# Weighted sums by key in one walk, the last key's sum handed to the next tile by ScalarE in two halves

### What does this kernel compute?

```python
# L2: e, h_src per edge; dst is the key
e_sum = jnp.zeros((n, h_), x.dtype).at[dst].add(e)
alpha = e / (e_sum[dst] + 1e-10)
msg = h_src * alpha[:, :, None]
out = jnp.zeros((n, h_, d_), x.dtype).at[dst].add(msg).reshape(n, h_ * d_)
...
# L3: src is the key
denom = jax.ops.segment_sum(e, src, num_segments=n)
alpha = e / denom[src]
out = jax.ops.segment_sum(alpha[:, :, None] * vs, src, num_segments=n)
x = _layernorm(x + out.reshape(n, Fv))
```

### What does the change do?

Both phases use a new class. ScalarE copies partition 0 of the last tile's sums from PSUM into slot 0 of the next tile's values, half by half (256 columns), and then the weights' sum; each half has its own PSUM bank and semaphore. The values are scaled into a ring of four tiles instead of in place. The first pass, `pick`, `earlier` and the DRAM tables are gone; the ring of sums in PSUM has two places where it had four, and the last layer's scatter is issued seven steps behind the gather where it was eight.

```diff
+class ChainedSums:
+    HALF = D // 2
+    def __init__(self, nc, f, s, order, values, weights):
+        self.nc, self.s, self.order, self.values, self.weights = nc, s, order, values, weights
+        self.key_out = f.sb("key_out", [P, SLOTS])
+        self.v, self.sel = f.sb("v", [P, 4, D]), f.sb("sel", [P, 4, P])
+        self.ps_r = [f.psum(f"r{b}", [P, 2 * D]) for b in range(2)]
+        self.ps_z = [f.psum(f"z{b}", [P, 512]) for b in range(2)]
+        self.keys_loaded, self.v_done, self.sel_ready = f.sem("keys_loaded"), f.sem("v_done"), f.sem("sel_ready")
+        self.summed = [f.sem(f"summed{h}") for h in range(2)]
+        self.carried = [f.sem(f"carried{h}") for h in range(2)]
+        self.summed_z, self.carried_z = f.sem("summed_z"), f.sem("carried_z")
+    def sum_half(self, t, h):
+        return self.ps_r[t.slot(2)][:, h * D:h * D + self.HALF]
+    def sum_heads(self, t):
+        return self.ps_r[t.slot(2)][:].rearrange("p (b n) -> p b n", b=2)[:, :, 0:self.HALF].rearrange("p b (h d) -> p b h d", d=DH)
+    def half(self, h):
+        return slice(h * self.HALF, h * self.HALF + self.HALF)
+    def load_keys(self, sp):
+        sp.dma_start(self.key_out[:], self.order.key_out.partition_broadcast(P)).then_inc(self.keys_loaded, 16)
+    def scale(self, dve, t):
+        if t.reuses(4):
+            dve.wait_ge(self.summed[1], t.m - 3)
+        self.nc.vector.tensor_tensor(
+            self.v[:, t.slot(4), :].rearrange("p (h d) -> p h d", d=DH), self.values[:, bass.ts(t.m, D)].rearrange("p (h d) -> p h d", d=DH),
+            self.weights[:, bass.ts(t.m, H)].unsqueeze(2).to_broadcast([P, H, DH]), ALU.mult).then_inc(self.v_done, 1)
+    def select(self, dve, t):
+        if t.reuses(4):
+            dve.wait_ge(self.summed_z, t.m - 3)
+        self.nc.vector.tensor_scalar(self.sel[:, t.slot(4), :], self.key_out[:, bass.ts(t.m, P)], self.order.key_in_col[:, bass.ds(t.m, 1)],
+                                     None, ALU.is_equal).then_inc(self.sel_ready, 1)
+    def carry(self, act, t):
+        r, before = t.slot(4), t.back(1)
+        act.wait_ge(self.v_done, t.m + 1)
+        for h in range(2):
+            act.wait_ge(self.summed[h], t.m)
+            self.nc.scalar.activation(self.v[0:1, r, self.half(h)], self.sum_half(before, h)[0:1, :], ACT.Copy).then_inc(self.carried[h], 1)
+        act.wait_ge(self.summed_z, t.m)
+        self.nc.scalar.activation(self.weights[0:1, bass.ts(t.m, H)], self.ps_z[before.slot(2)][0:1, 0:H], ACT.Copy).then_inc(self.carried_z, 1)
+    def sums(self, pe, t, divided, inverted):
+        r, first = t.slot(4), t.known() and t.m == 0
+        pe.wait_ge(self.sel_ready, t.m + 1)
+        pe.wait_ge(self.v_done, t.m + 1)
+        if t.reuses(2):
+            pe.wait_ge(divided[0], divided[1](t.m - 1))
+        for h in range(2):
+            if not first:
+                pe.wait_ge(self.carried[h], t.m)
+            pe.matmul(self.sum_half(t, h), self.sel[:, r, :], self.v[:, r, self.half(h)], start=True, stop=True).then_inc(self.summed[h], 1)
+        if not first:
+            pe.wait_ge(self.carried_z, t.m)
+        if t.reuses(2):
+            pe.wait_ge(inverted[0], inverted[1](t.m - 1))
+        pe.matmul(self.ps_z[t.slot(2)][:, 0:H], self.sel[:, r, :], self.weights[:, bass.ts(t.m, H)], start=True, stop=True).then_inc(self.summed_z, 1)
 def weighted_sums(nc, s, order, name, values, weights, small=0.0):
     with phase(nc, name) as f:
...
+        sums = ChainedSums(nc, f, s, order, values, weights)
         blank = f.sb("blank", [P, D])
...
+        a, rz = f.sb("a", [P, 4, D]), f.sb("rz", [P, 4, 2 * H])
+        blank_ready, blank_stored, a_steps = f.sem("blank_ready"), f.sem("blank_stored"), f.sem("a_steps")
         stored = [f.sem(f"stored{b}") for b in range(4)]
         AS = 2 if small == 0.0 else 3
         @f.block.sync
         def _(sp):
...
+            sums.load_keys(sp)
             sp.wait_ge(blank_ready, 1)
             sp.dma_start(s.edge_out[SLOTS:SLOTS + P, :], blank[:]).then_inc(blank_stored, 16)
...
             def step(t):
                 t = t.back(4)
...
         @f.block.vector
         def _(dve):
...
             nc.vector.memset(blank[:], 0.0).then_inc(blank_ready, 1)
...
             asteps = Steps(dve, a_steps, AS)
...
+            def step(t):
+                now, t = t, t.back(2)
+                if now.exists(ET):
+                    sums.scale(dve, now)
+                    if now.known() and now.m == 0:
+                        dve.wait_ge(sums.keys_loaded, 16)
+                    sums.select(dve, now)
                 if t.exists(ET):
...
                     r = t.slot(4)
                     st = asteps.tile(t.m)
...
+                    z = sums.ps_z[t.slot(2)][:, 0:H]
+                    dve.wait_ge(sums.summed_z, t.m + 1)
+                    if not (t.known() and t.m == ET - 1):
+                        dve.wait_ge(sums.carried_z, t.m + 1)
                     if small:
                         st(nc.vector.tensor_scalar(rz[:, r, H:2 * H], z, small, None, ALU.add))
                         z = rz[:, r, H:2 * H]
...
+                    st(nc.vector.reciprocal(rz[:, r, 0:H], z))
                     if t.reuses(4):
                         dve.wait_ge(stored[r], 16 * t.turn(4))
+                    if not (t.known() and t.m == ET - 1):
+                        for h in range(2):
+                            dve.wait_ge(sums.carried[h], t.m + 1)
                     st.last(nc.vector.tensor_tensor(
...
+                        a[:, r, :].rearrange("p (b h d) -> p b h d", b=2, d=DH), sums.sum_heads(t),
+                        rz[:, r, 0:H].rearrange("p (b h) -> p b h", b=2).unsqueeze(3).to_broadcast([P, 2, H // 2, DH]), ALU.mult))
+            tiles(dve, ET, 2, step, peeled=2)
         @f.block.scalar
         def _(act):
...
+            def step(t):
+                if not (t.known() and t.m == 0):
+                    sums.carry(act, t)
+            tiles(act, ET, 0, step)
         @f.block.tensor
         def _(pe):
...
+            def step(t):
+                sums.sums(pe, t, (a_steps, lambda n: AS * n), (a_steps, lambda n: AS * n))
+            tiles(pe, ET, 0, step)
 def weighted_rows(nc, s, order, name, values, weights, table, out):
...
     with phase(nc, name) as f:
         U = 8
...
+        sums = ChainedSums(nc, f, s, order, values, weights)
+        a, rz = f.sb("a", [P, 2, D]), f.sb("rz", [P, 4, H])
         xk, y, z = f.sb("xk", [P, 8, D]), f.sb("y", [P, 4, D]), f.sb("z", [P, 4, D])
         norm = Norm(nc, f, s, "n", 4)
...
+        rz_done, a_done, y_done, z_done = (f.sem(n) for n in ("rz_done", "a_done", "y_done", "z_done"))
         gathered = [f.sem(f"gathered{b}") for b in range(8)]
         scattered = [f.sem(f"scattered{b}") for b in range(4)]
         @f.block.sync
         def _(sp):
...
+            sums.load_keys(sp)
         @f.block.gpsimd
         def _(pool):
             def step(t):
...
+                t8 = t.back(7)
                 if t.exists(ET):
                     r = t.slot(8)
                     if t.reuses(8):
...
                     gather(nc, t, order.key_idx, table, xk[:, r, :], gathered[r])
                 if t8.exists(ET):
                     scatter_rows(nc, pool, t8, order.final_idx, z, z_done, out, scattered)
...
+            unrolled(ET, 7, step, U)
             for b in range(4):
                 pool.wait_ge(scattered[b], 16 * (ET // 4))
         @f.block.vector
         def _(dve):
...
+            def step(t):
                 t2, t3, t4 = (t.back(k) for k in (2, 3, 4))
+                if t.exists(ET):
+                    sums.scale(dve, t)
+                    if t.known() and t.m == 0:
+                        dve.wait_ge(sums.keys_loaded, 16)
+                    sums.select(dve, t)
                 if t2.exists(ET):
...
+                    dve.wait_ge(sums.summed_z, t2.m + 1)
+                    if not (t2.known() and t2.m == ET - 1):
+                        dve.wait_ge(sums.carried_z, t2.m + 1)
+                    nc.vector.reciprocal(rz[:, t2.slot(4), :], sums.ps_z[t2.slot(2)][:, 0:H]).then_inc(rz_done, 1)
                 if t3.exists(ET):
                     dve.wait_ge(y_done, t3.m + 1)
                     norm.chunk(dve, t3, y[:, t3.slot(4), :])
                 if t2.exists(ET):
                     r = t2.slot(4)
                     dve.wait_ge(rz_done, t2.m + 1)
+                    if not (t2.known() and t2.m == ET - 1):
+                        for h in range(2):
+                            dve.wait_ge(sums.carried[h], t2.m + 1)
                     nc.vector.tensor_tensor(
...
+                        a[:, t2.slot(2), :].rearrange("p (b h d) -> p b h d", b=2, d=DH), sums.sum_heads(t2),
+                        rz[:, r, :].rearrange("p (b h) -> p b h", b=2).unsqueeze(3).to_broadcast([P, 2, H // 2, DH]), ALU.mult).then_inc(a_done, 1)
                 if t4.exists(ET):
                     norm.invert(dve, t4)
                 if t3.exists(ET):
...
```

(135 more changed lines are left out.)

### What did one profiled run look like?

One profiled execution on the slowest core, in us unless ns is written; L12 is line 12 of the kernel. 1 busy time (PEld: TensorE's weight loads), 2 busy tenths in 40 slices (PEclk: granted clock), 3 DMA queues, 4 the chain that ended last, 5 costly groups with the idle time before them and its releaser, 6 DMA issues. The chain is left out here.

```text
span 2873.7 us, 42177 instructions
## 1 busy us (share of the span) xinstructions
PE 2314.4 (81%) x10820; PEld 1718.9 (60%) x10820; DVE 1857.3 (65%) x4864; ACT 1135.0 (39%) x2425; POOL 1221.9 (43%) x1032
## 2 busy tenths in 40 slices
PE   3319959997999996978888858996766669999775
PEld 3207748885888874756566638982422258888432
DVE  7837858996222225549999974556799942222577
ACT  0003328896222222326666662330077742222123
POOL 1754516764222210008877754530199922222136
PEclk9659979998999997989888878998899979999876
DMA  1133446775222212125444433321599941122225
GB/s 46 39 115 105 123 139 197 244 245 189 59 59 58 58 31 85 62 102 164 158 147 147 149 109 114 108 73 45 210 337 362 361 151 57 57 58 58 75 90 175
DMA packets 173826, 370.96 MB, mean 129 GB/s; under 512 B 37632, under 2 KB 39394, under 8 KB 172980
## 3 DMA queue, kind: packets, MB, share of 16 engines
q1 hardware_dynamic: 123188, 212.53, 21.3%
q0 software_dynamic: 50560, 157.58, 18.3%
HBM read 242.58 MB, written 127.52 MB: 129 GB/s over the span
## 5 line engine op out<-in xcount | busy, mean ns | idle before, releaser
L584 POOL DMA_INDIRECT qkv_xo<-x_d,other_idx x80 | 75.6, 945 | 533.5 <-PE qkv_ps_tk L573 505.5
L1329 DVE TENSOR_TENSOR qkv_prod<-qkv_ps_k,qkv_q 128x512 f32<-128x512 f32 x80 | 55.3, 692 | 314.2 <-PE qkv_ps_k L566 314.2
L584 POOL DMA_INDIRECT ffn_g<-edge_out_d,place x80 | 96.2, 1203 | 269.2 <-DMA ffn_b2n<-in_ln_b 248.8
L1369 ACT ACTIVATE values<-qkv_ps_v 128x512 f32 (+1 forms) x80 | 47.8, 597 | 392.9 <-PE qkv_ps_v L566 392.9
L584 POOL DMA_INDIRECT res_g<-edge_out_d,place x80 | 111.4, 1393 | 167.0 <-DMA res_shift<-in_gat_b 151.3
L1318 DVE TENSOR_TENSOR qkv_x_o_lo<-qkv_ps_to,qkv_x_o_hi 128x512 fp32r<-128x512 f32 x80 | 55.3, 691 | 178.1 <-ACT qkv_x_o_hi L1357 178.1
L1557 PE MATMUL res_ps_y<-res_x,packed 128*128 128x512 f32 x160 | 90.3, 646 | 84.5 <-DMA res_g<-edge_out_d,place 48.7
L1877 PE MATMUL ffn_ps_f<-ffn_w,ffn_hid 65*128 65x512 f32 x160 | 95.7, 682 | 60.7 <-ACT ffn_hid L1841 59.0
L398 POOL DMA_INDIRECT table_d<-pay,slot x80 | 113.9, 1424 | 66.2 <-issue 66.2
L1614 POOL TENSOR_TENSOR sage_y<-sage_x,sage_half 128x512 f32<-128x512 f32 x80 | 103.7, 1296 | 84.6 <-ACT sage_z L638 66.8
L883 ACT ACTIVATE agg_hi<-agg_ps_t 128x512 fp32r<-128x512 f32 x80 | 47.9, 598 | 225.0 <-PE agg_ps_t L573 225.0
(11 more groups left out here) (337 smaller groups left out, 7607.1 us busy)
## 6 DMA issues: line engine op xcount, KB each, us to landing
edge_out_d<-agg_o SPq DMA_DIRECT2D x80, 256.0 KB, 2.0
sage_x<-in_x SPq DMA_DIRECT2D x80, 256.0 KB, 3.1
x_d<-sage_z SPq DMA_DIRECT2D x80, 256.0 KB, 2.7
ffn_x<-x_d SPq DMA_DIRECT2D x80, 256.0 KB, 2.6
x_d<-ffn_z SPq DMA_DIRECT2D x80, 256.0 KB, 2.0
res_x<-x_d SPq DMA_DIRECT2D x80, 256.0 KB, 5.0
x_d<-res_z SPq DMA_DIRECT2D x80, 256.0 KB, 4.1
out<-res_z SPq DMA_DIRECT2D x80, 256.0 KB
```

The lines of the kernel that those rows point to most:

```text
L584: nc.gpsimd.indirect_dma_start(out=out, out_offset=None, in_=table, in_offset=bass.IndirectOffsetOnAxis(ap=idx[:, t.m:t.m + 1], axis=0)).t ...
L1329: nc.vector.tensor_tensor(prod[:, b, :], ps_k[:], q[:, b, :], ALU.mult).then_inc(k_read, 1)
```

### How long did it take before?

| | before |
|---|---|
| median of 3 runs | 2876.3 us (2876.29 to 2876.99) |
| the profiled execution, its own time | 2875.51 us |
| its span | 2873.7 us |
| granted TensorE clock over the span | 0.902 |
| busy: TensorE, VectorE, ScalarE, GpSimd | 81%, 65%, 39%, 43% |

### What was expected?

VectorE was to bound the last layer's walk (19 us less), TensorE's falling clock to stretch the third's (4 us less), deleted walks and trips outweighing scaling and key loads: together 23 us less, 2854 us, between 2840 and 2870.

### Faster or slower?

Faster: a run takes 1.4% less time than it did.

The changed kernel takes 2837.06 us (median of 4 runs, 2833.79 to 2839.38) against 2876.37 us, a ratio of 0.9862 with a 95% interval of 0.9845 to 0.9879: 39 us less, where the forecast of 2854 us meant 22, and 3 us below the range. Its profiled execution took 2835.84 us, with a span of 2833.7 us.

A forecast was written before the change was run, and what follows sets the result against it.

The forecast's parts named there:

- VectorE sets the walk of the last layer: Last layer's remaining walk: VectorE needs about 3.0 us a tile, 120 us in all; phase some 19 us less.
- one term: Scaling moved into the remaining walk, charged to VectorE at 0.69 us a tile in both layers.
- TensorE's clock stretches the third layer's tile to 2.1 us: Third layer's walk: TensorE idles, its clock may fall; 2.1 us a tile, 84 us in all, phase 4 us less.
- the chain of carries costs nothing: Both walks: carry copies, two halves of a 572 ns copy and a 146 ns one, under 1 us a tile, don't bind.
- case for a slower kernel: Sum, copy, next sum at half clock: 3.0 us a tile in third layer, 3.4 in last; 2905 us; slower: chance 0.06.
- the load of the keys comes to light: Start of both phases: the walk waits for the keys' load of 10.0 us, which the first walk used to hide.

### Why was the prediction right in direction and wrong in size?

The main cause of the gain is that both layers' sums lose one of two walks and a trip through DRAM, while the walk that stays grows by less than these cost. In the last layer a first walk of 40 us, a trip of 8 us and 5 us of preparation go; what comes is a wait of 9.1 us for the keys and 0.49 us more in each of forty tiles (2.91 us, where the second walk took 2.42), so that the last matmul ends 125.4 us after the phase begins instead of 148.9. The phase, from the issue of the keys' load to the end, falls from 166.4 to 142.5 us. In the third layer the first walk and the trip go too, the tile grows from 1.20 us in the second walk to 1.92, and the phase, from the keys' load to the first instruction of the next stage, falls from 104.8 to 91.0 us. With the change made in the third layer alone the kernel took 2861.3 us against 2877.72, and there that phase lasted 90.5 us and the last layer's 166.2, as before: the two gains add up.

**That VectorE sets the walk of the last layer: right, with one term too large.** The prediction put its 2.28 us of work a tile and 0.69 us of scaling together to about 3.0 us. The trace shows 2.91 us, with VectorE busy for 114.20 of 116 us. With the scaling left out behind the fourth tile the period fell to 2.44 us. The load and the walk took 125.4 us, up to the last matmul, where 130 were forecast, and most of these 4.6 us are the size of one term: a scaling is recorded with 0.68 us, but the next instruction of VectorE begins 0.60 us after the scaling's start (2003.29 and 2003.89 us in one tile of the third layer, and 0.60 in the last layer too), so it holds the engine for 0.60, and 0.09 us less than the 0.69 charged make 3.6 us in forty tiles. The Trainium skill ("Perfetto Trace Analysis", section "Per-instruction lifecycle: what the profiler-reported window actually captures") says that the recorded window of such an instruction runs on until its writes are acknowledged, while the next may begin its reads when execution ends; the trace agrees, with 0.68 recorded against 0.60 held.

**That TensorE's clock stretches the third layer's tile to 2.1 us: the step that failed.** The prediction found 1.8 us of VectorE's work a tile and 1.2 us of TensorE's, and then, because TensorE would idle and its clock might fall as in the last layer, took 2.1 us. VectorE's work was rightly sized: it was busy for 69.63 us in 40 tiles, 1.74 us each. But the clock fell only now and then: the walk was granted 0.87 on average, with 0.50 at its start and in five later stretches of about two tiles each, and VectorE set the period through high and low clock alike: 1.83 to 2.12 us (the last tile aside), 1.92 on average. The clock's price is not refuted by this, only its amount. In the last layer, granted 0.51, TensorE was busy for 89.45/40 = 2.24 us a tile, and by that estimate a third-layer walk held at 0.50 would have taken more than 1.92.

From the phase's start to the end of the last division the third layer took 87.9 us, where 97 were forecast: some 9 of the 17 us between the forecast 2854 us and the measured 2837, and 7 of these 9 are the tile, 0.18 us in each of forty. With the 4.6 us of the last layer and 2.3 us in stages with the same code, that is 16 of the 17.

**That the chain of carries costs nothing: right for two halves, and in the third layer for them alone.** The prediction's case for a slower kernel was that the chain of sum, copy and next sum, at half clock, would take 3.0 us a tile there. It did not come, yet it is real: with one copy of 512 elements in place of two of 256, the third layer's tile took 2.86 us at a granted clock of 0.50, its phase 128.1 us instead of 91.0, and the whole kernel 2874.99 us, nearly all of the gain lost. An extra matmul on constants, which kept TensorE at work during the copy, brought the clock to 1.00 and the phase to 92.0 us. So the halves are worth 37 us, and nearly all of it through the clock: at a granted 1.00 the whole copy costs 1.0 us.

How the halves do it stands in the rows. Both walks began at half clock, behind the wait for the keys. With whole copies TensorE then waited 0.60 us for the copy in every tile, and the clock stayed at 0.50. With halves one half is summed while the other is copied: at half clock a tile's sums followed the last tile's with hardly any idle time (none at the start of the walk, 0.15 us at most in the later low stretches), and each time the clock went back to 1.00. At 1.00 TensorE does wait, 0.4 to 0.8 us a tile for VectorE's division, and the clock fell five times behind such waits.

In the last layer, where VectorE needs 2.91 us anyway, the phase with the whole copy lasted 143.7 us against 142.5.

**That the load of the keys comes to light: right.** VectorE waited 7.8 us for it in the third layer and 9.1 us in the last, where the prediction charged 10 us for each load from its issue; the first sum of the third layer began 9.4 us after that issue.

What stays open: every second tile of the third layer takes 2.03 us instead of 1.86, with 0.23 us of idle time ahead of the division that the profile lays on a copy of ScalarE's. It comes in the loop alone: between divisions issued ahead of the loop the tile takes 1.83 us, but for the first. What it waits for wasn't tried.

### What carries over to other kernels?

Where two passes over data become one, price the pass that stays by the sequence of its busiest engine and by what each instruction holds that engine, from start to the next start, and not by the recorded duration. Where a value must go from one engine to another and back in every step, cut it in parts so that one part travels while the next is computed: here the parts let TensorE work at half clock without idle time, and the clock came back, while with the whole copy it stayed low. A load that a deleted pass used to hide belongs in the sum.

### What did the runs show of the hardware?

A loop that leaves TensorE idle for 0.60 us in every 2.87, the one with the whole copy, began at half clock and stayed there for 116 us, although the records show TensorE busy for 90.94 of them. One extra matmul in these waits (two records, 0.68 us at the high clock) brought the clock to 1.00; the same chain then took 1.93 us a tile, and the phase lost 36 us. The Trainium skill ("TensorE: Matmul & The Clock Gate", section "What's actually happening") says that the throttled state is the default and that activity releases it; the trace agrees, with 0.50 without the extra matmul and 1.00 with it.
